# A routed-expert transformer layer on one core: row transposes two pairs ahead and behind the first products, weight steps and destinations on different steps, denominators on ScalarE

## The chip, the cores and the metric

The kernel runs on one core of a Trainium2 chip. The metric is the device time of one launch in microseconds (us). One launch computes the whole layer.

## The reference

The input is x of shape (2, 2048, 256), 4096 tokens of 256 channels. Two blocks follow each other, each with a residual and a layer norm.

```python
qkv = einsum('bnc,dc->bnd', x, w_qkv); agent = einsum('bnc,c->bn', q, w_conv1)
# softmaxes over channels and over tokens give one value row per batch
x = _layernorm(x + agent_tok * agent_v[:, None, :])
scores = softmax(x @ gate_w.T)                     # 8 experts
top_vals, top_idx = top_k(scores, 2)               # 2 per token, weights are the softmax values
h = x @ W1[e].T; y, g = split(h, 2); eo = (y * silu(g)) @ W2[e].T   # hidden 192
z = sum of weight * eo over the 2 chosen experts + shared gated MLP (hidden 384)
x = _layernorm(x + z)
```

## The kernel before, in words

**Stages.** The attention block and the first layer norm come first. Then seven of the eight groups of 512 tokens go through routing and the shared MLP (`group(g)`), while GpSimd scatters each token row twice into a DRAM table `rows_in` sorted by expert. Then comes the expert stage, which the change is about, then the last group's shared MLP and the second layer norm's end.

**The expert stage.** The sorted rows make 71 blocks of 128 rows, each of one expert, taken as 36 pairs j. `pairs(step)` calls each engine's own `step(i, at)` for i = 0 to 37; `at(d)` gives pair i + d if there is one. So the order of the work on an engine is the order of the statements in its `step`, and each engine's queue is strictly in order. Between the engines only semaphores order the work. The products are split into high and low parts, so a first product is six matmuls of a block and a second one five.

For one pair j the work is, with the lines of the kernel before:

- SyncE loads the rows of a block from `rows_in` into `xq` (L443). It reads the block's row number from SBUF with `row_of` (L434) first. `load_rows(j)` waits for `s_bxp`, that pair j - 4 has been transposed, and for `s_to`, that the destinations of the pairs that used the buffer have been computed (L439, L440). `xq` holds four pairs.
- TensorE transposes the rows: `block_transposes`, four transposes (L1085). ScalarE copies them to `bxhi` (`block_hi`, L747), VectorE subtracts to `bxlo` (`block_lo`, L1473).
- TensorE makes the first product, 12 matmuls (L1121). ScalarE takes Silu (L805), VectorE multiplies in two pieces (`bprod`, L1599 and L1601).
- TensorE transposes the products, three transposes (L1132, L1133). ScalarE copies them (`bhhi`, L808), VectorE subtracts in three pieces (L1606, L1608, L1610).
- TensorE makes the second product, 10 matmuls (L1152), into the one bank `bank_y`. ScalarE scales it by the row's weight into `by` (L823, twice), which is the evacuation. GpSimd scatters each block to `rows_out` (L648).

TensorE waits for `s_byev` (L1141) before the second product of pair j: the evacuation of pair j - 1 must be over, since `bank_y` is one buffer.

**The row weights** are computed for two pairs (a quad q, pairs 2q and 2q + 1) at once. `destinations(q)` on VectorE compares and subtracts (L1558, L1560, writes `below`), and forms the scatter's places (L1563, L1566, signals `s_to`). ScalarE takes Tanh of `below` (L812, signals `s_tanh`). `weights(q)` on VectorE is seven small instructions (L1572 to L1584), the first of them 1 - tanh, the denominators.

**Order before.** ScalarE in step i: copy of pair i + 1, Silu of i, product copy of i - 1, in even steps Tanh, evacuation of i - 2. TensorE: transposes of i + 1, first product of i, product transposes of i - 1, second product of i - 2. VectorE: `block_lo` of i + 1, in even steps `destinations`, in odd ones `weights`, products of i, subtractions of i - 1, then the tables of the expert blocks (i = 1, 2, 4, 5) and, from i = 19, statistics of the second layer norm (`MEASURED`, `SCALED`), which wait for the results that GpSimd adds by DMA (`xs<-rows_out`).

**The start.** `rest_ends` and `rest_rows` on VectorE (i = 1, 2) make the entries of a table (last instruction L1389). TensorE spreads it (`spread_table(1)`, L1037) in step 4, ahead of that step's first product.

Of the kernel before, what the change touches and what calls it, by code (L numbers as in the profile page):

```python
# [23 lines left out]
ALU = mybir.AluOpType  # L24
ACT = mybir.ActivationFunctionType
# [4 lines left out]
P = 128  # L30
# [18 lines left out]
PAIRS = NBK // 2  # L49
# [7 lines left out]
FULL = 16  # L57
# [16 lines left out]
def width(j):  # L74

    return 2 if 2 * j + 1 < BLOCKS else 1
# [18 lines left out]
def post_norm_layer(nc, x, w_qkv, w_kv_t, w_conv, gate_t, w1_t, w2_t, ws1_t, ws2_t, out):  # L95
# [3 lines left out]
    with ExitStack() as ctx:  # L99
        def sb(name, shape, dt=F32):  # L100
            return ctx.enter_context(nc.sbuf_tensor(name, shape, dt))
# [63 lines left out]
        weight = sb("weight", [P, 2, 4])  # L165
# [148 lines left out]
        def dot_at(kind, b, t):  # L314
# [6 lines left out]
                    30: (4, 0), 31: (4, 1), 36: (5, 0)}  # L321
        SCALED = {24: 0, 30: 1, 33: 2}
# [64 lines left out]
        def _(sp):  # L387
# [48 lines left out]
            def load_rows(j, known=None):  # L436

                if j >= 4:
                    sp.wait_ge(s_bxp, j - 3)  # L439
                    sp.wait_ge(s_to, (j - 4) // 2 + 1)  # L440
                for b in range(2 * j, 2 * j + width(j)):
                    r = known[b] if known else row_of(b)
                    sp.dma_start(xq[j // 2 % 2][:, b % 4], rows_in[bass.ds(r, P), :]).then_inc(s_ld[j % 4], 16)  # L443
# [5 lines left out]
            for j in range(4):  # L449
                load_rows(j)  # L450
            known = {b: row_of(b) for b in range(8, FULL)}
            pads = {4: range(0, 1), 6: range(1, 5), 7: range(5, E)}
            sp.wait_ge(s_ends, 1)
            for j in range(4, FULL // 2):
                for e in pads.get(j, ()):
                    r = sp.value_load(zrow[0:1, e:e + 1], min_val=0, max_val=ROWS - P)
                    sp.dma_start(rows_in[bass.ds(r, P), :], clear[:]).then_inc(s_pad, 16)
                load_rows(j, known)
# [3 lines left out]
            sp.wait_ge(s_tbl, 2)  # L462
            for j in range(FULL // 2, PAIRS):
                load_rows(j)
# [40 lines left out]
        def _(pool):  # L505
# [112 lines left out]
            ROUGH = {21: 0, 27: 1, 30: 2}  # L618
# [46 lines left out]
        def _(act):  # L665
# [133 lines left out]

            def step(i, at):  # L800
                if (j := at(1)) is not None and j > 1:
                    block_hi(j)
                if (j := at(0)) is not None:
                    act.wait_ge(s_bh, j + 1)
                    act.activation(bsg[j % 2][:, 0:width(j)], bank_h[j % 2][:, 0:width(j), H:F], ACT.Silu).then_inc(s_bsg, 1)  # L805
                if (j := at(-1)) is not None:
                    act.wait_ge(s_bhp, j + 1)
                    act.activation(bhhi[j % 2].rearrange("p (b k) t -> p b k t", b=2)[:, 0:width(j)],  # L808
                                   both_sides(width(j)), ACT.Copy).then_inc(s_bhhi, 1)
                if (j := at(0)) is not None and j % 2 == 0:  # L810
                    act.wait_ge(s_below, j // 2 + 1)
                    act.activation(tanh[:], below[:], ACT.Tanh, scale=0.5).then_inc(s_tanh, 1)  # L812
                if (j := at(-2)) is not None:
                    if j < BY_BLOCK:
                        act.wait_ge(s_by, results_signalled(j + 1))
                    if j >= 4:
                        act.wait_ge(s_st[j % 4], stored(j % 4, j))
                    act.wait_ge(s_weight, j // 2 + 1)
                    for b in range(width(j)):
                        if j >= BY_BLOCK:  # L820
                            act.wait_ge(s_by, results_signalled(j) + b + 1)
                        at_w = 2 * (j % 2) + b
                        ins = act.activation(by[j % 4][:, b * C:(b + 1) * C], result(j, b), ACT.Copy,  # L823
                                             scale=weight[:, j // 2 % 2, at_w:at_w + 1])
                        if j >= BY_BLOCK:
                            ins.then_inc(s_byev, 1)
                    if j < BY_BLOCK:
                        ins.then_inc(s_byev, 1)

                if i in FINISHED:  # L830
                    finish_tiles(halves(*FINISHED[i]))
# [30 lines left out]
        def _(pe):  # L862
# [240 lines left out]
            def step(i, at):  # L1103
                if (j := at(1)) is not None and j > 1:
                    block_transposes(j)
                if (j := at(0)) is not None:
# [17 lines left out]
                    if j == 0:  # L1124
                        places(LAST)
                if (j := at(-1)) is not None:
# [46 lines left out]
        def _(vec):  # L1173
# [394 lines left out]
            def weights(q):  # L1568

                low, exp = exps[:, 0], exps[:, 1]  # L1570
                vec.wait_ge(s_tanh, q + 1)
                vec.tensor_scalar(low, tanh[:], -1.0, 1.0, ALU.mult, ALU.add).then_inc(s_soft[0], 1)  # L1572
# [11 lines left out]
                vec.scalar_tensor_tensor(weight[:, q % 2], second[:, q % 2], 1.0, share[:, 1], ALU.add,  # L1584
                                         ALU.mult).then_inc(s_weight, 1)

            def step(i, at):
                if (j := at(1)) is not None:
                    if j > 1:
                        block_lo(j)  # L1590
                    if j % 2:
                        destinations(j // 2)
                if (j := at(0)) is not None:
                    if j % 2:
                        weights(j // 2)
# [17 lines left out]
                if i == 4:  # L1613
                    rows_of(1)
                if i == 1:
                    rest_ends()
# [116 lines left out]
```

## Time and profile before

| | us |
|---|---|
| median of three runs | 343.17 |
| lowest and highest | 340.47 and 343.73 |
| the profiled execution | 343.02 |
| its span, first to last instruction | 341.2 |

| engine | busy, us | share | instructions |
|---|---|---|---|
| PE (matmul) | 310.6 | 91% | 2190 |
| VectorE | 269.7 | 79% | 1101 |
| GpSimd | 206.0 | 60% | 241 |
| ScalarE | 191.3 | 56% | 424 |

The profiled execution takes 1.82 us more than its span. Busy shares are means over all stages; the expert stage runs from 167.3 us, the first L1121, to about 319 us, the end of the last L1152. In the rows "PEld" is TensorE's weight load, which overlaps the matmuls, and "PEclk" is the granted TensorE clock, 1.00 for full speed. A time in brackets is the engine's idle time before the row and what ended it.

### The profile page before, as it was taken

Reading aid. Unit: us, or ns where it says so; the run is one execution under the profiler, and the core shown is the slowest. Engines: PE = TensorE matmul, PEld = TensorE weight load, DVE = VectorE, ACT = ScalarE, POOL = GpSimd, SP = SyncE. Lnnn points to the kernel's source line nnn. Section 1 sums busy time; section 2 is a strip of 40 time slices with the busy share of each in tenths; the row PEclk is TensorE's granted clock in tenths of the full one; section 3 lists DMA queues with packets and bytes.
Section 4 is the critical chain, followed back from the end, with each engine's and each line's share of the span. In section 5 each row is a group of like instructions: output and inputs, shape, how many; then the busy total and the mean of one; then the engine's idle time right before and its main releaser. Section 6 shows DMA issues by size and latency. Waiting matters only on the chain.

```text
span 341.2 us, 7797 instructions
## 1 busy us (share of the span) xinstructions
PE 310.6 (91%) x2190; PEld 277.1 (81%) x2190; DVE 269.7 (79%) x1101; ACT 191.3 (56%) x424; POOL 206.0 (60%) x241
## 2 busy tenths in 40 slices
PE   3788799999999989999999999999899999998970
PEld 2465688779888879888898999999899999887860
DVE  2886679865889898975899877777689989789786
ACT  1035686737555454555455655565556588668563
POOL 4039750746777858876576445457656856776670
PEclk9979999999999999999999999999999999999997
DMA  6977520211192212173267544448997988975953
GB/s 224 369 257 242 160 65 0 82 50 64 66 252 68 80 48 79 52 193 98 98 211 226 151 133 139 127 130 193 254 189 193 246 195 189 246 223 147 353 193 123
DMA packets 31383, 54.63 MB, mean 160 GB/s; under 512 B 4880, under 2 KB 22544, under 8 KB 31344
## 3 DMA queue, kind: packets, MB, share of 16 engines
q1 hardware_dynamic: 23136, 29.82, 29.5%
q0 software_dynamic: 8208, 24.32, 25.3%
q8 instruction: 20, 0.33, 0.4%
q14 instruction: 19, 0.16, 0.2%
HBM read 29.73 MB, written 24.40 MB: 159 GB/s over the span
## 4 chain that ended last, share of the span: by engine, by line
PE 38%; DVE 26%; POOL 11%; DMA 10%; issue 6%; ACT 6%; SPq 3%; DVEq 0%; POOLq 0%; ACTq 0%
PE bank L1121 14%; PE bank L1152 8%; POOL rows_in L590 5%; DMA stage<-ws_t 4%; PE bank L1004 4%; PE bank L988 3%; PE bank L1085 3%; DVE xs L1249 3%; DVE mix L1452 3%; PE bank L1028 3%; DVE htlo L1458 2%; DMA stage<-rows_in 2%; DMA xs<-rows_out 2%; POOL w1lo L546 2%; PE bank L1132 2%
## 5 line engine op out<-in xcount | busy, mean ns | idle before, releaser
L648 POOL DMA_INDIRECT rows_out<-stage,place x71 | 69.4, 977 | 53.8 <-ACT stage L823 38.5
L590 POOL DMA_INDIRECT rows_in<-x,slot x64 | 64.8, 1013 | 44.1 <-DVE slot L1364 27.5
L1121 PE MATMUL bank<-w1hi,bx 128*128 x284 | 64.2, 347 | 1.7 <-DVE bx L1473 1.2
L1121 PEld LDWEIGHTS bank<-w1hi,bx 128*128 128x128 f32 x284 | 48.3, 188 | 3.0 <-issue 2.7
L805 ACT ACTIVATE stage<-bank 128x384 f32<-128x384 f32 (+1 forms) x36 | 17.5, 487 | 40.0 <-PE bank L1121 39.9
L823 ACT ACTIVATE stage<-bank,weight 128x256 f32<-128x256 f32 x71 | 30.2, 471 | 14.8 <-PE bank L1152 14.7
L1121 PE MATMUL bank<-w1lo,bx 128*128 x142 | 36.3, 336 | 0.0
L1473 DVE TENSOR_TENSOR bx<-bank,bx 128x512 fp32r<-128x512 f32 (+1 forms) x36 | 24.5, 684 | 12.2 <-ACT bx L747 11.6
L1028 PE MATMUL bank<-ws2hi,hthi 128*128 128x256 f32 x96 | 28.5, 297 | 3.6 <-DVE htlo L1458 2.4
L1004 PE MATMUL bank<-xthi,ws1hi 128*128 128x512 f32 x96 | 31.3, 407 | 0.0
L1004 PE MATMUL bank<-xtlo,ws1hi 128*128 128x512 f32 x96 | 29.9, 393 | 0.0
L1004 PE MATMUL bank<-xthi,ws1lo 128*128 128x512 f32 x96 | 29.8, 391 | 0.0
L739 ACT ACTIVATE mix<-bank 128x512 f32<-128x512 f32 x24 | 14.2, 590 | 26.3 <-PE bank L1004 26.3
L1028 PE MATMUL bank<-ws2lo,hthi 128*128 128x256 f32 x96 | 26.7, 278 | 0.0
L1028 PE MATMUL bank<-ws2hi,htlo 128*128 128x256 f32 x96 | 26.7, 278 | 0.0
L1189 DVE CUSTOM_DVE_ANT_0 junk<-xs,bank 128x256 f32<-128x256 f32 x64 | 22.8, 415 | 4.1 <-DMA xs<-x 2.9
L743 ACT ACTIVATE hthi<-mix 128x512 fp32r<-128x512 f32 x24 | 15.1, 628 | 19.4 <-DVE mix L1452 19.4
L1121 PEld LDWEIGHTS bank<-w1lo,bx 128*128 128x128 f32 x142 | 25.7, 188 | 0.0
L1028 PEld LDWEIGHTS bank<-ws2hi,hthi 128*128 128x128 f32 x96 | 18.1, 188 | 6.6 <-DVE htlo L1458 6.0
L1152 PE MATMUL bank<-w2hi,hthi 128*128 x71 | 22.7, 320 | 0.0
L747 ACT ACTIVATE bx<-bank 128x512 fp32r<-128x512 f32 (+1 forms) x36 | 21.2, 590 | 2.7 <-PE bank L1085 2.7
L1458 DVE TENSOR_TENSOR htlo<-mix,hthi 128x512 fp32r<-128x512 f32 x24 | 17.7, 739 | 6.0 <-ACT hthi L743 5.2
(251 smaller groups left out, 869.7 us busy)
## 6 DMA issues: line engine op xcount, KB each, us to landing
stage<-rows_in SPq DMA_DIRECT2D x71, 133.0 KB
xs<-rows_out POOLq DMA_DIRECT2D x12, 512.0 KB, 7.1
xs<-x SPq DMA_DIRECT2D x8, 512.0 KB, 8.6
out<-xs SPq DMA_DIRECT2D x7, 512.0 KB, 4.4
stage<-w_t SPq DMA_DIRECT2D x8, 384.0 KB, 4.0
rows_in<-clear SPq DMA_DIRECT2D x16, 133.0 KB
rows_out<-stage,place POOLq DMA_INDIRECT x71, 3.2
stage<-w_t SPq DMA_DIRECT2D x2, 512.0 KB, 3.9
```

The costliest lines, as they stand in the source:

```text
L590: pool.indirect_dma_start(rows_in[0:E * CAP, :], bass.IndirectOffsetOnAxis(slot[:, q * G + t, k:k + 1], 0), x2[q % 2][:, t, :], None).then ...
L648: pool.indirect_dma_start(rows_out[:, :], bass.IndirectOffsetOnAxis(place[:, 2 * j + b:2 * j + b + 1], 0), by[j % 4][:, b * C:(b + 1) * C] ...
L747: act.activation(bxhi[j % 2][:, 0:C * width(j)], bank_x[j % 2][:, 0:C * width(j)], ACT.Copy).then_inc(s_bxhi, 1)
L805: act.activation(bsg[j % 2][:, 0:width(j)], bank_h[j % 2][:, 0:width(j), H:F], ACT.Silu).then_inc(s_bsg, 1)
L823: ins = act.activation(by[j % 4][:, b * C:(b + 1) * C], result(j, b), ACT.Copy, scale=weight[:, j // 2 % 2, at_w:at_w + 1])
L1004: mm = pe.matmul(bank[:], w[:, k, o:o + P], xt[:, k, :], start=(a == 0), stop=(a == len(steps) - 1))
L1028: mm = pe.matmul(bank[:, (t % 2) * C:(t % 2 + 1) * C], ht[:, m, t * P:(t + 1) * P], w[:, m, :], start=(t % 2 == 0 and n == 0 and a == 0), ...
L1121: mm = pe.matmul(bank_h[j % 2][:, b, 0:F], bx[j % 2][:, (2 * b + k) * P:(2 * b + k + 1) * P], w[:, bass.ds(e, 1), k, :], start=(a == 0), s ...
L1152: mm = pe.matmul(result(j, b), ht, w[:, bass.ds(e, 1), :], start=(a == 0), stop=(a == len(steps) - 1))
L1189: vec.tensor_tensor_reduce(junk[:, nth % 2, :], xs[:, tile, :], row, 1.0, 0.0, ALU.mult, ALU.add, dst[:, b, t:t + 1]).then_inc(s_dot, 1)
L1458: vec.tensor_tensor(htlo[:, c, :], prod[buf(g, m)], hthi[:, c, :].bitcast(F32), ALU.subtract).then_inc(s_ht, 1)
L1473: vec.tensor_tensor(bxlo[j % 2][:, at], bank_x[j % 2][:, at], bxhi[j % 2][:, at].bitcast(F32), ALU.subtract).then_inc(s_bx, 1)
```

## The change

It touches the expert stage and nothing before it. On TensorE, ScalarE and VectorE the row transposes, `block_hi` and `block_lo` are for pair i + 2 in place of i + 1, and stand later in the step: on TensorE behind the first product, on ScalarE behind Silu, on VectorE behind the subtractions. `destinations(q)` moves behind `block_lo` in step 2q - 1, `weights(q)` to the head of step 2q. ScalarE's Tanh moves to step 2q - 1, and a second ScalarE instruction behind it forms 1 - tanh; VectorE's L1572 goes. `weight` has three buffers. SyncE reads the row numbers of a pair ahead of the waits. Two statistics, one `ROUGH` and one `SCALED` come a step later.

```diff
--- before.py
+++ after.py
@@ -162,7 +162,7 @@
         exps = sb("exps", [P, 2, 4, E])
         share = sb("share", [P, 2, 4])
         second = sb("second", [P, 2, 4])
-        weight = sb("weight", [P, 2, 4])
+        weight = sb("weight", [P, 3, 4])
         onesb = sb("onesb", [P, P], BF16)
         trib = sb("trib", [P, P], BF16)
         ln2t = sb("ln2t", [P, 5, NT])
@@ -318,8 +318,8 @@
 
         NEWTONS = [(0, 2 * G), (2 * G, 4 * G), (4 * G, 5 * G), (5 * G, 6 * G), (6 * G, 7 * G), (7 * G, NT)]
         MEASURED = {19: (0, 0), 20: (0, 1), 21: (1, 0), 22: (1, 1), 24: (2, 0), 25: (2, 1), 27: (3, 0), 28: (3, 1),
-                    30: (4, 0), 31: (4, 1), 36: (5, 0)}
-        SCALED = {24: 0, 30: 1, 33: 2}
+                    31: (4, 0), 32: (4, 1), 36: (5, 0)}
+        SCALED = {24: 0, 30: 1, 34: 2}
         FINISHED = {25: (0, 0), 26: (0, 1), 27: (1, 0), 28: (1, 1), 31: (2, 0), 32: (2, 1), 33: (3, 0), 34: (3, 1),
                     35: (4, 0), 36: (4, 1)}
         STATS = [(q, h) for q in range(NG) for h in range(2)]
@@ -433,35 +433,41 @@
 
                 return sp.value_load(brow[0:1, b:b + 1], min_val=0, max_val=ROWS - P)
 
-            def load_rows(j, known=None):
+            def rows_of(j):
+
+                return [row_of(b) for b in range(2 * j, 2 * j + width(j))]
+
+            def load_rows(j, rows):
 
                 if j >= 4:
                     sp.wait_ge(s_bxp, j - 3)
                     sp.wait_ge(s_to, (j - 4) // 2 + 1)
-                for b in range(2 * j, 2 * j + width(j)):
-                    r = known[b] if known else row_of(b)
-                    sp.dma_start(xq[j // 2 % 2][:, b % 4], rows_in[bass.ds(r, P), :]).then_inc(s_ld[j % 4], 16)
+                for b, r in enumerate(rows):
+                    sp.dma_start(xq[j // 2 % 2][:, (2 * j + b) % 4], rows_in[bass.ds(r, P), :]).then_inc(s_ld[j % 4], 16)
 
             sp.wait_ge(s_wlo, PIECES)
             for n in range(2):
                 sp.wait_ge(s_sc[n], 16 * K * G * ((FULL_AFTER + 1 - n) // 2))
             sp.wait_ge(s_tbl, 1)
             for j in range(4):
-                load_rows(j)
-            known = {b: row_of(b) for b in range(8, FULL)}
+                load_rows(j, rows_of(j))
+            known = [rows_of(j) for j in range(4, FULL // 2)]
             pads = {4: range(0, 1), 6: range(1, 5), 7: range(5, E)}
             sp.wait_ge(s_ends, 1)
             for j in range(4, FULL // 2):
                 for e in pads.get(j, ()):
                     r = sp.value_load(zrow[0:1, e:e + 1], min_val=0, max_val=ROWS - P)
                     sp.dma_start(rows_in[bass.ds(r, P), :], clear[:]).then_inc(s_pad, 16)
-                load_rows(j, known)
+                load_rows(j, known[j - 4])
+            sp.wait_ge(s_tbl, 2)
+            rows = rows_of(FULL // 2)
             for n in range(2):
                 sp.wait_ge(s_sc[n], 16 * K * G * NP)
             sp.wait_ge(s_pad, 16 * (IDLE + E))
-            sp.wait_ge(s_tbl, 2)
             for j in range(FULL // 2, PAIRS):
-                load_rows(j)
+                load_rows(j, rows)
+                if j + 1 < PAIRS:
+                    rows = rows_of(j + 1)
 
             results = rows_out[0:DUMMY].rearrange("(k b p j) c -> k b p j c", k=K, b=B, p=P)
 
@@ -615,7 +621,7 @@
 
             ADDS = {12: (0, 0), 13: (1, 0), 14: (0, 1), 16: (1, 1), 17: (2, 0), 19: (2, 1), 20: (3, 0), 22: (3, 1), 24: (4, 0),
                     26: (4, 1), 29: (5, 0), 31: (5, 1)}
-            ROUGH = {21: 0, 27: 1, 30: 2}
+            ROUGH = {21: 0, 27: 1, 31: 2}
 
             def scale_and_shift(n):
 
@@ -797,19 +803,27 @@
             def halves(q, h):
                 return range(q * G + 2 * h, q * G + 2 * h + 2)
 
+            def weight_terms(q):
+
+                act.wait_ge(s_below, q + 1)
+                act.activation(tanh[:], below[:], ACT.Tanh, scale=0.5).then_inc(s_tanh, 1)
+                act.wait_ge(s_tanh, q + 1)
+                act.activation(exps[:, 0], tanh[:], ACT.Copy, scale=-1.0, bias=1.0).then_inc(s_soft[0], 1)
+
             def step(i, at):
-                if (j := at(1)) is not None and j > 1:
-                    block_hi(j)
                 if (j := at(0)) is not None:
                     act.wait_ge(s_bh, j + 1)
                     act.activation(bsg[j % 2][:, 0:width(j)], bank_h[j % 2][:, 0:width(j), H:F], ACT.Silu).then_inc(s_bsg, 1)
+                if (j := at(2)) is not None:
+                    block_hi(j)
                 if (j := at(-1)) is not None:
                     act.wait_ge(s_bhp, j + 1)
                     act.activation(bhhi[j % 2].rearrange("p (b k) t -> p b k t", b=2)[:, 0:width(j)],
                                    both_sides(width(j)), ACT.Copy).then_inc(s_bhhi, 1)
-                if (j := at(0)) is not None and j % 2 == 0:
-                    act.wait_ge(s_below, j // 2 + 1)
-                    act.activation(tanh[:], below[:], ACT.Tanh, scale=0.5).then_inc(s_tanh, 1)
+                if i == 0:
+                    weight_terms(0)
+                if (j := at(1)) is not None and j % 2 == 0:
+                    weight_terms(j // 2)
                 if (j := at(-2)) is not None:
                     if j < BY_BLOCK:
                         act.wait_ge(s_by, results_signalled(j + 1))
@@ -821,7 +835,7 @@
                             act.wait_ge(s_by, results_signalled(j) + b + 1)
                         at_w = 2 * (j % 2) + b
                         ins = act.activation(by[j % 4][:, b * C:(b + 1) * C], result(j, b), ACT.Copy,
-                                             scale=weight[:, j // 2 % 2, at_w:at_w + 1])
+                                             scale=weight[:, j // 2 % 3, at_w:at_w + 1])
                         if j >= BY_BLOCK:
                             ins.then_inc(s_byev, 1)
                     if j < BY_BLOCK:
@@ -1101,8 +1115,6 @@
             pe.wait_ge(s_wlo, PIECES)
 
             def step(i, at):
-                if (j := at(1)) is not None and j > 1:
-                    block_transposes(j)
                 if (j := at(0)) is not None:
                     if j % 2 == 0 and j:
                         if 2 * j == FULL:
@@ -1123,6 +1135,8 @@
                     mm.then_inc(s_bh, 1)
                     if j == 0:
                         places(LAST)
+                if (j := at(2)) is not None:
+                    block_transposes(j)
                 if (j := at(-1)) is not None:
                     pe.wait_ge(s_bpr, j + 1)
                     if j >= 1:
@@ -1568,8 +1582,6 @@
             def weights(q):
 
                 low, exp = exps[:, 0], exps[:, 1]
-                vec.wait_ge(s_tanh, q + 1)
-                vec.tensor_scalar(low, tanh[:], -1.0, 1.0, ALU.mult, ALU.add).then_inc(s_soft[0], 1)
                 vec.wait_ge(s_soft[0], q + 1)
                 vec.reciprocal(low, low).then_inc(s_soft[1], 1)
                 vec.wait_ge(s_soft[1], q + 1)
@@ -1581,18 +1593,17 @@
                 vec.wait_ge(s_soft[3], q + 1)
                 vec.reciprocal(share[:, 1], share[:, 0]).then_inc(s_soft[5], 1)
                 vec.wait_ge(s_soft[5], q + 1)
-                vec.scalar_tensor_tensor(weight[:, q % 2], second[:, q % 2], 1.0, share[:, 1], ALU.add,
+                vec.scalar_tensor_tensor(weight[:, q % 3], second[:, q % 2], 1.0, share[:, 1], ALU.add,
                                          ALU.mult).then_inc(s_weight, 1)
 
             def step(i, at):
-                if (j := at(1)) is not None:
-                    if j > 1:
-                        block_lo(j)
-                    if j % 2:
-                        destinations(j // 2)
+                if i == 0:
+                    destinations(0)
+                if i == 1:
+                    weights(0)
+                if (j := at(1)) is not None and j % 2 and j > 1:
+                    weights(j // 2)
                 if (j := at(0)) is not None:
-                    if j % 2:
-                        weights(j // 2)
                     vec.wait_ge(s_bsg, j + 1)
                     used = width(j)
                     product = bprod[j % 2].rearrange("p (q t) -> p q t", t=P)[:, 0:2 * used - 1:2]
@@ -1612,6 +1623,10 @@
 
                 if i == 4:
                     rows_of(1)
+                if (j := at(2)) is not None:
+                    block_lo(j)
+                    if j % 2:
+                        destinations(j // 2)
                 if i == 1:
                     rest_ends()
                 if i == 2:
```

## Rows read from the trace of the kernel before

**Rows 1.** Windows: PE, PEld, DVE, ACT, POOL busy us (count), PEclk, DMA, GB/s

```profile
195.00:203.00 8.00, 8.00 (x60) 7.93 (x59) 6.00 (x24) 4.70 (x12) 3.84 (x4) 1.00 0.47 135
...
291.00:299.00 8.00, 6.79 (x52) 6.49 (x50) 5.52 (x23) 5.02 (x12) 5.65 (x6) 1.00 0.96 256
```

**Rows 2.** Timeline, TensorE, one step: start us, us, engine, line, operation, tiles

```profile
199.03 0.95 PE L1121 MATMUL bank<-w1hi,bx 128*128 x4
...
201.20 0.38 PE L1132 MATMUL bank<-ident,stage 128*128 128x128 f32 x2
...
201.44 0.36 PE L1152 MATMUL bank<-w2hi,hthi 128*128 x1
...
202.69 0.60 PE L1085 MATMUL bank<-ident,stage 128*128 128x128 f32 x4
...
203.05 0.94 PE L1121 MATMUL bank<-w1hi,bx 128*128 x4
```

**Rows 3.** Timeline, ScalarE, the same step

```profile
201.40 0.49 ACT L805 ACTIVATE stage<-bank 128x384 f32<-128x384 f32 x1 [1.20 <-PE bank L1121]
201.78 0.59 ACT L808 ACTIVATE hthi<-bank 128x512 fp32r<-128x512 f32 x1
202.26 0.23 ACT L812 ACTIVATE tanh<-below 128x32 f32<-128x32 f32 x1
202.89 0.84 ACT L823 ACTIVATE stage<-bank,weight 128x256 f32<-128x256 f32 x2 [0.40 <-PE bank L1152]
203.62 0.60 ACT L747 ACTIVATE bx<-bank 128x512 fp32r<-128x512 f32 x1
```

**Rows 4.** Timeline, VectorE, the same step and the next

```profile
200.23 0.69 DVE L1473 TENSOR_TENSOR bx<-bank,bx 128x512 fp32r<-128x512 f32 x1 [0.53 <-ACT bx L747]
...
200.91 0.18 DVE L1560 TENSOR_TENSOR below<-stage 128x32 f32<-128x32 f32 x1
...
202.46 0.41 DVE L1606 TENSOR_TENSOR htlo<-bank,hthi 128x256 fp32r<-128x256 f32 x1
...
203.18 0.29 DVE L1610 TENSOR_TENSOR hthi<-bank,hthi 64x128 fp32r<-64x128 f32 x1
...
204.86 0.17 DVE L1572 TENSOR_SCALAR exps<-tanh 128x32 f32<-128x32 f32 x1
...
206.19 0.42 DVE L1599 TENSOR_TENSOR stage<-bank,stage 128x256 f32<-128x256 f32 x1
```

**Rows 5.** Timeline, all engines, where TensorE stood at a wait in step 4

```profile
184.64 0.29 DVE L1610 TENSOR_TENSOR hthi<-bank,hthi 64x128 fp32r<-64x128 f32 x1
...
184.96 0.69 DVE L1473 TENSOR_TENSOR bx<-bank,bx 128x512 fp32r<-128x512 f32 x1
...
185.08 0.41 PE L1132 MATMUL bank<-ident,stage 128*128 128x128 f32 x2 [0.45 <-DVE hthi L1610]
...
185.33 0.27 PE L1133 MATMUL bank<-ident,stage 128*128 128x128 f32 x1
...
185.36 0.36 PE L1152 MATMUL bank<-w2hi,hthi 128*128 x1
...
185.64 0.60 ACT L808 ACTIVATE hthi<-bank 128x512 fp32r<-128x512 f32 x1 [0.48 <-PE bank L1133]
```

**Rows 6.** The chain that ended last (start, us), two pieces of it

```profile
181.10 0.22 DVE entry L1389
...
236.28 7.58 DMA stage<-rows_in
```

**Rows 7.** Waits in the expert stage: us in total, times, longest us

```profile
PEld bank L1085 <- DMA stage<-rows_in: 1.1, 1, 1.1
...
PE bank L1132 <- DVE hthi L1610: 2.3, 5, 1.2
...
DVE bst L1643 <- DMA xs<-rows_out: 2.1, 1, 2.1
...
PE bank L1121 <- DVE bx L1473: 1.2, 1, 1.2
```

## The prediction

> **What bounds the kernel now.** I read the windows first. In 195 to 203 us of the expert stage TensorE is busy for all of 8.00 us at clock 1.00, while VectorE has 6.00 and ScalarE 4.70 [rows 1]. So the middle of the stage runs at TensorE's pace, and what the other engines save there is worth nothing by itself. The timeline of one step gives that pace: the first product begins at 199.03 and the next step's at 203.05, so a step is 4.02 us [rows 2]. Only places where TensorE stands can be won back: 291 to 299 has 6.79 us of work in 8.00 [rows 1], and the waits name the rest, below.
>
> **What the reordering does to TensorE itself.** It issues the same 4 + 12 + 3 + 10 matmuls a step. I cost the order at nothing: the step is the sum of its blocks with no hole between them, and I see no gap at a change from transposes to products [rows 2]. Between "a little less" and "a little more" I have no row that says otherwise, so it is 0, plus or minus 0.02 us a step, 0.7 us over 36.
>
> **A step of the new order, counted from its first L1121 = 0.** The first product takes 2.17 us (199.03 to 201.20). Transposes are 0.11 apart and last 0.27 (L1132 twice is 0.38; L1133 alone 0.27 in [rows 5]). So L1085 of pair i + 2 runs 2.17 to 2.77, L1132 starts at 2.61, the three end at 3.10, and L1152 starts at 2.85 (0.24 behind L1132, as now) [rows 2].
> ScalarE: Silu L805 at 2.37 to 2.86 (201.40 to 201.89), the copy L747 from 2.81 (transposes' end 2.77 plus a hand-over of 0.04: 185.60 to 185.64 in [rows 5]) to 3.41, L808 at 3.30 (back to back instructions overlap by 0.11: L808 with 0.59 is followed after 0.48 by L812) to 3.89 [rows 3]. In a step without Tanh the evacuation L823 follows L1152 by 1.45 as now (201.44 to 202.89), 4.30 to 5.14.
>
> **The new wait, and what is behind it.** In every odd step i = 2q - 1 ScalarE's Tanh of quad q stands before the evacuation of pair i - 2 and needs `below`, which VectorE now computes last in the same step: behind L1606 to L1610, which wait for ScalarE's L808, and behind `block_lo`. Before, `below` was computed ahead of the products and Tanh (202.26) ran in a hole. Now, from [rows 4] and the spacing in [rows 5]: L1606 starts at about 3.94 (0.05 after L808), L1610 0.72 later at 4.66, L1473 0.32 later at 4.98, L1560 0.68 later at 5.66, and it ends at 5.84. Tanh runs 5.87 to 6.10. The new copy starts at 6.13. ScalarE has no copy of this size in the rows; the nearest is Tanh itself on the same 128x32 tile, 0.23 us [rows 3]. Less the overlap of 0.11 and rounded down for a copy, it holds the engine for 0.10 to 0.12; at the ends, 0 and 0.23. So L823 starts at about 6.25 and its pair ends at 7.09.
> Who waits for that: TensorE's second product of pair i - 1, in step i + 1, which may not overwrite `bank_y`. Its place is 4.02 + 2.85 = 6.87. Before, the evacuation ended at 4.70 (203.73) and the second product came at 6.43, a slack of 1.73 us [rows 2, 3]. The new delay of the evacuation is 6.25 - 4.30 = 1.95. The hand-over to TensorE costs 0.15 where it waits just for L1610 (184.93 to 185.08) and at most 0.43 to the L1152 behind (185.36) [rows 5]; I take the middle, 0.29. Stall: 7.09 + 0.29 - 6.87 = **0.51 us in every odd step**, 0.27 with a free copy and the short hand-over, 0.78 with both dear.
> Nothing hides it: the queue behind L1152 on TensorE is the next first product, and the chain starts again from that step's own L1121, so the stalls add. The even step absorbs its own lateness (Silu about 0.6 us late, evacuation over about 1.1 us into the next odd step). From i = 5 to 33 that is 15 steps: **+7.7 us** (4.1 to 11.7).
>
> The Trainium skill, "ScalarE: Activation LUTs", section "What ACT_TABLE_LOAD costs", prices an ACTIVATE with immediate scale and bias at 186 ns + 0.833 ns per element, with 93 ns of overlap, so 213 ns and 120 ns of engine time for 32 elements. No run here shows this copy yet; by the page's figure, an estimate, the stall would be 0.02 us longer and the 15 steps 8.0 us.
>
> **L1572 off VectorE** saves it 0.17 us in 18 steps [rows 4]. VectorE has 2 us of room in a pair of steps, so 0; at the end of the stage, where it is full, it is inside the terms below.
>
> **The start.** The entries of the second table end at 181.10 + 0.22 and are on the chain [rows 6]. In the new VectorE order `weights(1)` (204.86 to 206.19 is 1.33, less about 0.2 for L1572) and `block_lo(4)` (0.69) stand ahead of them [rows 4]: about 1.8 us later, and the first product of step 4 is behind `spread_table`. In return the wait of 0.45 at 185.08 goes [rows 5], since VectorE then has no long work ahead of those subtractions. **+1.3 us**, between 0 and 2. The step 3 stall is inside it.
>
> **What is won back.** TensorE waited 1.1 us for a row load [rows 7], of 7.58 us from issue to landing [rows 6]. In the new order the rows of pair j are needed 1.49 us earlier (4.02 - 2.17 - 0.36), the release by `s_to` falls at about the same time, SyncE has the row numbers at hand and issues sooner, and each pair of steps is 0.5 longer. I count the 1.1 as gone; the lower bound is that it stays. VectorE stood 2.1 us for the added results [rows 7] in step 30, ahead of `block_lo`; that gave the 1.2 us before L1121 and passed on as lateness to some of the five waits for L1610 (2.3 in all) [rows 7]. The statistics are now a step later and `block_lo` is two pairs ahead, so the 2.1 goes. In the last step `weights(17)` is no longer ahead of the last products: 0.5 of the 2.3. Together **-3.7 us** (-2 to -4.5).
>
> **Sum.** +7.7 + 1.3 - 3.7 = +5.3. The profiled execution took 343.0, 0.15 under the median of 343.17, so I make no allowance: **348.3 us**. With the ends of the stall alone 344.7 to 352.3.
>
> **Rivals.**
> A. *TensorE never feels the wait; the holes close* (faster). ScalarE's evacuation would have to be over by 6.58, that is the chain from L808 to L823 0.51 us shorter than I count, for instance because VectorE's small instructions overlap more. For it: half a microsecond is a small difference of two long sums. Against it: every link is a measured spacing. Then 343.0 + 1.3 - 3.7 = 340.6, and 339.3 if the start costs nothing. It decides at a stall of (3.7 - 1.3)/15 = 0.16 us: under that the kernel is faster. Chance 0.20.
> B. *Row loads come late*. In 291 to 299 the DMA engines are busy for 0.96 of the time [rows 1], and one load took 7.58 us. If SyncE's earlier issue gives nothing, a load that lands just in time now is 1.49 late, and TensorE is stopped in mid-step. With four such loads, 6.0 less the 2.0 that four stalls then swallow: 348.3 + 4.0 = 352.3. Chance 0.12.
> C. *The clock falls*. The clock kept 1.00 over 291 to 299 with 1.21 us of work missing in 8.00 [rows 1], so stalls of 0.5 us in 8.5 should leave it. If two pairs of steps ran at the lower level, 1.2 for 2.4 GHz, each 8.04 us of products would double: +16, 364 us. Chance 0.02. The Trainium skill, "TensorE: Matmul & The Clock Gate", section "A second HAM failure mode: psum-queue depth-cycling", tells of a kernel whose short idles between matmul groups made the clock oscillate, which is the pattern that this change brings; the trace so far does not bear it out.
> D. *The change does nothing to the bound*: stalls and holes even out or the old order's slack covers both, 343. Chance 0.06.
>
> **How the numbers follow.** Forecast 0.60, at 348.3 with its own range of 345 to 353. This kernel's measurement tells about 1% from no change, 339.7 to 346.6. Of the forecast's 0.60 I give 0.43 to over 346.6 and 0.17 to within. With B and C: slower 0.57. A is split evenly at 339.7 to 340.6: 0.10 same, 0.10 faster; with D: same 0.33. The range takes in A's upper part, D and most of B: 341 to 353.5, leaving out A's lower half, C and the tails.
>
> **What would show it.** In the profile after: Tanh waits about 2 us for L1560's successor, some 16 times, and TensorE's second product waits for the evacuation, about 0.5 us in every second step, which makes pairs of steps 8.5 us long against 8.04. In A the pairs stay 8.04 and no such wait shows. In B the transposes behind the first product wait for `stage<-rows_in` several times. In C a window of the stage has a clock under 1.00. The prediction is wrong if VectorE's `below` comes by 5.3 after the step's start, or if the evacuation does not stand behind Tanh.

## The result: 350.27 us against 342.15, slower

| | before | after |
|---|---|---|
| median, us | 342.15 (4 runs) | 350.27 (4 runs) |
| lowest and highest | 340.47 to 343.73 | 349.10 to 352.61 |
| ratio to before | | 1.0235, interval 1.0183 to 1.0287 |
| profiled execution and its span | 343.02, 341.2 | 352.61, 350.9 |

The runs of the two kernels do not overlap, so the kernel after is slower. Whether by more than 2% is open, since the interval goes from 1.8% to 2.9%. Forecast were 348.3 us and a range of 341 to 353.5. Ratios, here and below, compare fast runs alone with fast runs of the kernel before from the same session, and so are not quotients of the medians shown. The page of the kernel after, busy time first, then the chain that ended last by engine:

```profile
PE 317.6 (91%) x2190; PEld 280.8 (80%) x2190; DVE 269.6 (77%) x1083; ACT 192.9 (55%) x442; POOL 206.8 (59%) x241
...
PE 39%; DVE 28%; ACT 12%; DMA 8%; POOL 6%; issue 4%; SPq 2%; DVEq 0%; ACTq 0%
...
L809 ACT ACTIVATE tanh<-below 128x32 f32<-128x32 f32 x18 | 4.1, 230 | 36.0 <-DVE below L1574 36.0
```

TensorE has the same 2190 matmuls. VectorE has 18 instructions fewer and ScalarE 18 more, which is the moved denominator. The chain had 6% of ScalarE before and now has 12%. The last row is the forecast sign: all 18 Tanh instructions wait for `below`, 36.0 us in all, 2.0 us each.

The waits of the kernel after in the expert stage and what follows it (total us, times, longest us):

```profile
ACT tanh L809 <- DVE below L1574: 36.0, 18, 3.5
...
PEld bank L1166 <- issue: 7.2, 15, 0.7
...
PE bank L1166 <- ACT stage L837: 3.6, 14, 0.5
...
DVE bst L1658 <- DMA xs<-rows_out: 1.6, 1, 1.6
...
PEld bank L1146 <- issue: 1.1, 2, 0.9
...
PEld bank L1099 <- DMA stage<-rows_in: 0.8, 1, 0.8
```

L1166 is the second product, L837 the evacuation, L1146 the products' transposes. TensorE's weight loads stand 15 times, 7.2 us, ahead of the second product. The matmul row shows only 3.6 because a matmul's record (0.28 us) lasts longer than the 0.12 to the next one. Of the waits of [rows 7] the one of the first product (L1133 now) for `bx` is gone; the added results and a row load still cost a wait each, 1.6 and 0.8 us, at other places.

One odd step of the kernel after, ScalarE, VectorE and TensorE. Its first product begins at 199.47, the two steps after at 203.48 and 208.03:

```profile
203.33 0.42 DVE L1617 TENSOR_TENSOR htlo<-bank,hthi 128x256 fp32r<-128x256 f32 x1 [0.41 <-ACT hthi L821]
...
204.38 0.69 DVE L1487 TENSOR_TENSOR bx<-bank,bx 128x512 fp32r<-128x512 f32 x1
...
205.06 0.18 DVE L1574 TENSOR_TENSOR below<-stage 128x32 f32<-128x32 f32 x1
```

```profile
205.28 0.23 ACT L809 ACTIVATE tanh<-below 128x32 f32<-128x32 f32 x1 [1.99 <-DVE below L1574]
205.54 0.23 ACT L811 ACTIVATE exps<-tanh 128x32 f32<-128x32 f32 x1
205.68 0.82 ACT L837 ACTIVATE stage<-bank,weight 128x256 f32<-128x256 f32 x2
206.39 0.49 ACT L816 ACTIVATE stage<-bank 128x384 f32<-128x384 f32 x1
```

```profile
203.48 0.85 PE L1133 MATMUL bank<-w1hi,bx 128*128 x4
...
206.21 0.27 PE L1147 MATMUL bank<-ident,stage 128*128 128x128 f32 x1
206.75 0.38 PE L1166 MATMUL bank<-w2hi,hthi 128*128 x1 [0.26 <-ACT stage L837]
...
208.03 0.88 PE L1133 MATMUL bank<-w1hi,bx 128*128 x4
```

Counted from 199.47, Tanh starts at 5.81 (5.87 forecast), the evacuation at 6.21 (6.25) and it is over at 7.03 (7.09). The second product starts at 7.28 (7.38), 0.25 us behind it, where 0.29 was taken. In [rows 5] the second product starts 0.03 us after the last of the product transposes (185.33 to 185.36); here it comes 0.54 after (206.21 to 206.75). That 0.51 is the stall. The chain that ended last goes through it (start, us, what):

```profile
205.28 0.24 ACT tanh L809
205.68 0.83 ACT stage L837 x2
206.51 0.24 issue
206.75 1.44 PE bank L1166 x10
208.19 2.15 PE bank L1133 x12
210.36 0.49 ACT stage L816
210.85 0.54 ACT bx L753
211.39 0.50 ACT hthi L821
211.91 0.42 DVE htlo L1617
...
212.97 0.69 DVE bx L1487
213.87 0.24 ACT tanh L809
214.27 0.83 ACT stage L837 x2
```

It is a closed loop over TensorE, ScalarE, VectorE, ScalarE and TensorE, 8.59 us from Tanh to Tanh (205.28 to 213.87) for two steps, where [rows 2] have 4.02 for one, 8.04 for two.

### The profile page after: what moved, and what is told of

Its sections match the earlier page's. It is cut to its first block, busy times and chain, and to the rows that moved or that the text cites. A ratio compares the mean times of both kernels' runs of the same rounds, so it can differ in the third digit from the quotient of the medians.

```text
span 350.9 us, 7796 instructions
## 1 busy us (share of the span) xinstructions
PE 317.6 (91%) x2190; PEld 280.8 (80%) x2190; DVE 269.6 (77%) x1083; ACT 192.9 (55%) x442; POOL 206.8 (59%) x241
## 4 chain that ended last, share of the span: by engine, by line
PE 39%; DVE 28%; ACT 12%; DMA 8%; POOL 6%; issue 4%; SPq 2%; DVEq 0%; ACTq 0%
PE bank L1133 12%; PE bank L1166 7%; PE bank L1018 6%; PE bank L1042 4%; DMA stage<-ws_t 4%; PE bank L1002 4%; DVE htlo L1472 3%; DVE bx L1487 3%; ACT stage L837 3%; DVE mix L1466 2%; DMA x<-rows_out 2%; DVE xs L1263 2%; POOL rows_in L596 2%; POOL w1lo L552 2%; PE bank L1099 2%
## 5 line engine op out<-in xcount | busy, mean ns | idle before, releaser
L596 POOL DMA_INDIRECT rows_in<-x,slot x64 | 64.5, 1008 | 46.2 <-DVE slot L1378 29.6
L1133 PE MATMUL bank<-w1hi,bx 128*128 x284 | 62.2, 340 | 1.1 <-issue 1.1
L1133 PEld LDWEIGHTS bank<-w1hi,bx 128*128 128x128 f32 x284 | 48.3, 188 | 1.6 <-issue 1.5
L1133 PE MATMUL bank<-w1lo,bx 128*128 x142 | 36.3, 336 | 0.0
L837 ACT ACTIVATE stage<-bank,weight 128x256 f32<-128x256 f32 x71 | 30.0, 469 | 5.7 <-PE bank L1166 5.7
L1018 PE MATMUL bank<-xthi,ws1lo 128*128 128x512 f32 x96 | 30.3, 397 | 0.0
L745 ACT ACTIVATE mix<-bank 128x512 f32<-128x512 f32 x24 | 14.2, 590 | 28.9 <-PE bank L1018 28.8
L1166 PE MATMUL bank<-w2hi,hthi 128*128 x71 | 23.0, 323 | 3.7 <-ACT stage L837 3.6
L1133 PEld LDWEIGHTS bank<-w1lo,bx 128*128 128x128 f32 x142 | 25.7, 188 | 0.0
L1610 DVE TENSOR_TENSOR stage<-bank,stage 128x256 f32<-128x256 f32 (+1 forms) x36 | 15.0, 416 | 12.1 <-ACT stage L816 11.9
L809 ACT ACTIVATE tanh<-below 128x32 f32<-128x32 f32 x18 | 4.1, 230 | 36.0 <-DVE below L1574 36.0
```

The source lines that it names most:

```text
L596: pool.indirect_dma_start(rows_in[0:E * CAP, :], bass.IndirectOffsetOnAxis(slot[:, q * G + t, k:k + 1], 0), x2[q % 2][:, t, :], None).then ...
L1018: mm = pe.matmul(bank[:], w[:, k, o:o + P], xt[:, k, :], start=(a == 0), stop=(a == len(steps) - 1))
L1133: mm = pe.matmul(bank_h[j % 2][:, b, 0:F], bx[j % 2][:, (2 * b + k) * P:(2 * b + k + 1) * P], w[:, bass.ds(e, 1), k, :], start=(a == 0), s ...
L1166: mm = pe.matmul(result(j, b), ht, w[:, bass.ds(e, 1), :], start=(a == 0), stop=(a == len(steps) - 1))
L1610: vec.tensor_tensor(product, bank_h[j % 2][:, 0:used, 0:P], bsg[j % 2][:, 0:used, 0:P], ALU.mult)
```

## The experiments

All ratios are to the kernel before, with their 95% intervals. The columns on the right are worked out from each profile: the length of a pair of steps in the undisturbed middle, the time from the first first product (pair 0) to the last (pair 35), and the time from there to the end of the span.

| kernel | median us | ratio | pair of steps | pairs 0 to 35 | behind |
|---|---|---|---|---|---|
| before | 342.15 | | 8.04 | 144.4 | 29.5 |
| after | 350.27 | 1.0235 (1.0183 to 1.0287) | 8.57 | 150.0 | 30.7 |
| evacuation ahead of Tanh | 341.45 | 0.9959 (0.9922 to 0.9995) | 8.02 | 141.4 | 31.5 |
| denominators back on VectorE | 346.54 | 1.0112 (1.0047 to 1.0176) | 8.30 | 146.5 | 30.3 |
| two more copies | 353.63 | 1.0319 (1.0242 to 1.0395) | 8.80 | 153.5 | 30.1 |
| destinations early | 341.08 | 0.9938 (0.9896 to 0.9980) | 8.01 | 140.5 | 30.5 |
| weight steps as before | 340.42 | 0.9945 (0.9909 to 0.9982) | 8.01 | 140.0 | 30.9 |
| before, statistics later | 342.04 | 1.0011 (0.9979 to 1.0043) | 8.03 | 140.4 | 30.8 |
| before, row numbers early | 340.54 | 0.9969 (0.9930 to 1.0008) | 8.03 | 141.9 | 29.1 |
| destinations early, start, stores | 338.81 | 0.9911 (0.9878 to 0.9945) | 8.01 | 140.5 | 28.9 |
| steps as before, stores swapped | 337.97 | 0.9843 (0.9799 to 0.9887) | 8.01 | 139.5 | 29.3 |
| before, statistics later, stores swapped | 341.75 | 0.9955 (0.9924 to 0.9986) | 8.04 | 140.9 | 29.6 |
| before, stores swapped | 343.11 | 1.0008 (0.9971 to 1.0046) | 8.04 | 143.9 | 29.5 |

The theory was the loop above. Its rival was that the transposes' new place costs the time, on TensorE or through the row loads.

**Evacuation ahead of Tanh.** The order on ScalarE alone is changed.

```diff
-                if i == 0: weight_terms(0)
-                if (j := at(1)) is not None and j % 2 == 0: weight_terms(j // 2)
                 if (j := at(-2)) is not None:
                     ...                            # evacuation of pair i - 2
+                if i == 0: weight_terms(0)
+                if (j := at(1)) is not None and j % 2 == 0: weight_terms(j // 2)
```

> Theory (the evacuation stands behind Tanh's wait on ScalarE, and TensorE's second product waits for it): with the evacuation ahead of Tanh and the copy, pairs of steps fall from 8.55 to 8.04 us, TensorE's waits for the evacuation vanish, and the time is about 342 us (350.3 less 15 times 0.53), 340.5 to 343.5. Rival (the row transposes two pairs ahead and behind the first product cost the time on TensorE or through the row loads): nothing changes, 350, pairs 8.55.

Measured 341.45: as the theory said, and the rival falls. The transposes are where the change put them, and the pair of steps is 8.02 us. Tanh still waits, 16.0 us in all, but nobody stands behind it:

```profile
ACT tanh L809 <- DVE below L1574: 16.0, 18, 2.3
ACT stage L833 <- PE bank L1166: 12.8, 29, 1.5
```

The second row is the evacuation, L833 here, waiting for the second product again, as in the kernel before, and no longer the other way round.

**Denominators back on VectorE.** The copy behind Tanh goes and L1572 of the kernel before comes back at the head of `weights`; all else is as after.

> Theory: the copy of 1 - tanh is one link of the chain, worth 0.10 to 0.12 us of ScalarE in each of 15 odd steps; back on VectorE the pairs take about 8.43 and the time is 1.6 us lower, 348.7. If ScalarE's room covered the copy, or under the rival, 350.3 as after.

Measured 346.54, 3.7 us below the kernel after, where 1.6 was expected. The direction holds, and the size is off by more than a factor of two. ScalarE in an odd step shows why:

```profile
203.20 0.23 ACT L809 ACTIVATE tanh<-below 128x32 f32<-128x32 f32 x1 [1.99 <-DVE below L1572]
203.33 0.82 ACT L835 ACTIVATE stage<-bank,weight 128x256 f32<-128x256 f32 x2
```

Without the copy the evacuation starts 0.13 us after Tanh's start; with it 0.40 (205.28 to 205.68 above). The copy must wait for Tanh's end, so Tanh no longer overlaps what follows: 0.26 to the copy's start and 0.14 to the evacuation's. The price of the moved instruction is 0.27 us a pair, and the pairs fell by 0.27, from 8.57 to 8.30.

**Two more copies.** The opposite edit, a dose, in the kernel after:

```diff
                 act.activation(exps[:, 0], tanh[:], ACT.Copy, scale=-1.0, bias=1.0).then_inc(s_soft[0], 1)
+                for n in range(2):
+                    act.activation(dose[:, n], tanh[:], ACT.Copy, scale=-1.0, bias=1.0)
```

> Two more copies of the same size, whose results nobody uses, stand behind the first one and ahead of the evacuation. Theory: each holds the chain for 0.12 us, so pairs take 8.55 + 0.24 = 8.79 and the time rises by 3.6 us to 353.9. Rival: ScalarE is busy for 55% and has room, so 350.3.

Measured 353.63, and 8.80 us a pair. The first copy and the two that wait for nothing:

```profile
203.39 0.23 ACT L812 ACTIVATE exps<-tanh 128x32 f32<-128x32 f32 x1
203.52 0.33 ACT L814 ACTIVATE dose<-tanh 128x32 f32<-128x32 f32 x2
203.76 0.82 ACT L840 ACTIVATE stage<-bank,weight 128x256 f32<-128x256 f32 x2
```

They hold the engine for 0.12 us each (203.52 to 203.76 for two), and each lengthens the pair by 0.12. ScalarE is busy for 55% of the time, and yet it passed on the whole 0.12 us of each copy, because it was on the loop.

**Destinations early.** They stay in step 2q - 1 but go ahead of the subtractions.

```diff
                 if (j := at(0)) is not None:
                     ...                            # products of pair i
+                if (j := at(2)) is not None and j % 2:
+                    vec.wait_ge(s_bxhi, j + 1)
+                    destinations(j // 2)
                 if (j := at(-1)) is not None:
                     ...                            # subtractions of pair i - 1
                 if (j := at(2)) is not None:
                     block_lo(j)
-                    if j % 2:
-                        destinations(j // 2)
```

> The destinations of quad q stay in step 2q - 1 but stand ahead of VectorE's subtractions, behind a wait for the copied rows. Theory: Tanh can start about 4.1 us into the step in place of 5.87 and the evacuation is over by 5.5, under the 6.58 at which TensorE would wait: pairs 8.04, about 342 us. Rival: 350.

Measured 341.08. Here ScalarE's order is the one of the kernel after, copy included, and only VectorE's changed. Tanh's waits fall from 36.0 us to this:

```profile
ACT tanh L809 <- DVE below L1574: 3.1, 4, 2.0
```

So the loop is opened at either of two of its links, and each gives the whole loss back.

**Weight steps as before.** The two-ahead transposes stay, and Tanh, copy, destinations and weights go back to the steps they had.

> The kernel after, with destinations ahead of the products in even steps, Tanh and the copy in even steps and the weights in odd ones, as before; the transposes stay two pairs ahead and behind the first products. Theory: Tanh's input is ready before ScalarE gets there, so the chain is gone: pairs of steps 8.04 us, 341 to 342.5. Rival (the place of the transposes costs): 350, pairs 8.55.

Measured 340.42. Without the new steps of the weights the change is a gain, 0.9945; they are what turned it into a loss. What the transposes' place gives of this gain is not shown, since the later statistics, the early row numbers and ScalarE's copy are in this kernel too; their pairs of 8.01 us against 8.04 are worth 0.5 us over 18 pairs. Step 4 begins 14.9 us after step 0, as before (15.0), where the kernel after has 16.0: the late tables at the start came with the weight steps too.

**Statistics later alone**, in the kernel before:

```diff
-                    30: (4, 0), 31: (4, 1), 36: (5, 0)}
-        SCALED = {24: 0, 30: 1, 33: 2}
+                    31: (4, 0), 32: (4, 1), 36: (5, 0)}
+        SCALED = {24: 0, 30: 1, 34: 2}
...
-            ROUGH = {21: 0, 27: 1, 30: 2}
+            ROUGH = {21: 0, 27: 1, 31: 2}
```

> The kernel before with the statistics of group 4, the third rough root and the third scaling one step later, nothing else. Theory: VectorE no longer stands 2.1 us for the added results ahead of block_lo in step 30, and the step that took 5.47 us (31 to 32) falls to about 4.1; the time falls by 1 to 2 us if nothing gives it back, so 341 to 342. Other view: the stage's end is bound by VectorE's own work or by a load, then it is 0.

In its profile steps 31 to 34 take 4.02, 4.04, 3.80 and 3.69 us, where the kernel before has 5.47, 4.69, 4.33 and 3.68. These are the first products at the place where before had its 1.2 us wait [rows 7]:

```profile
292.56 0.94 PE L1121 MATMUL bank<-w1hi,bx 128*128 x4
...
296.58 0.94 PE L1121 MATMUL bank<-w1hi,bx 128*128 x4
...
300.62 0.94 PE L1121 MATMUL bank<-w1hi,bx 128*128 x4
```

The stage got 4.0 us shorter (140.4 against 144.4), but the kernel did not get faster: 1.0011, an interval that leaves room for 0.7 us of gain. Only 2.7 of the 4.0 lie in steps 30 to 34 (19.6 us against 22.2). Another 1.7 lie in steps 18 to 20, where the profile of before had its wait for a row load, which this edit does not touch; the other steps lost 0.4. Behind the stage 1.3 was given back, 30.8 us against 29.5. That would leave a gain of 1.4; that the timed runs show less stays open.

**Row numbers early alone**, SyncE's part of the change in the kernel before.

> The kernel before with SyncE's part alone: row numbers read ahead of the waits. Theory: the load of pair 20, which TensorE waits 1.1 us for, is issued 1 to 2 us sooner, the step of 5.12 us (18 to 19) falls to about 4.1; at most 1.1 us in all, 341 to 342.5.

Measured 340.54, ratio 0.9969, with an interval that holds 1. In its profile TensorE waits for no row load; but the same wait was 1.1 us in the profile of before, 0.5 in that of the kernel with swapped stores alone, and absent with the statistics later alone, which do not touch the loads. The gain of this part is not shown.

**What was given back behind the stage.** In the last experiments the first loads of the last group's results stand ahead of the store of group 3 in SyncE's queue.

```diff
-            store_groups(range(4))
+            store_groups(range(3))
             ...                                    # load_last(0), load_last(1)
-            store_groups([4])
+            store_groups([3, 4])
```

With the destinations early this was tried together with another order at the start (the tables ahead of `block_lo(4)`, `weights(1)` behind them):

> The early destinations again, with the tables of the second expert blocks ahead of block_lo(4) and of weights(1) in step 2, and the first loads of the last group's results issued ahead of the store of group 3. Theory: the first product of step 4 comes 1.0 to 1.8 us earlier after step 3 (5.5 us a step becomes about 4.2), and the end of the kernel about 0.5 us sooner: about 339.5, 1.5 less than the early destinations alone.

Measured 338.81. The start gave only 0.2 us, where 1.0 to 1.8 was expected: step 4 begins at 15.9 in place of 16.1. The end gave 1.6 us (28.9 against 30.5).

> The kernel after with the weight steps as before, and with the first loads of the last group's results ahead of the store of group 3. Theory: the stage is free of the chain (340.4 measured for that alone), and the earlier loads save what the kernel with early destinations seemed to gain at its end, 1 to 1.5 us: about 339.2. If the swap does nothing: 340.4.

Measured **337.97, ratio 0.9843**, the fastest kernel of the study, 1.6% under before, and 3.5% under the median of the kernel after. The waits for those loads, first in the kernel with the weight steps as before, then with the stores swapped:

```profile
DVE xs L1640 <- DMA x<-rows_out: 2.4, 1, 2.4
```

```profile
DVE xs L1640 <- DMA x<-rows_out: 0.8, 2, 0.5
```

The loads' issues on SyncE, in the same order: they follow the store that waits for group 3, then they go ahead of it.

```profile
303.66 7.67 SPq L485 DMA_DIRECT2D out<-xs  x2
311.57 4.09 SPq L480 DMA_DIRECT2D x<-rows_out  x4
```

```profile
309.08 2.49 SPq L480 DMA_DIRECT2D x<-rows_out  x4
311.61 4.70 SPq L485 DMA_DIRECT2D out<-xs  x2
```

> The kernel before with the statistics a step later and the swapped loads. The stage alone gained 4 us of steps with later statistics in the one profile and gave some back behind the stage. Theory: the give-back is the wait for the last group's results, so with the swap the gain shows: 340 to 341. Other view: the last results come when the last scatter lands, so no gain over 342.

Measured 341.75, ratio 0.9955, where 340 to 341 was expected and the statistics later alone had 1.0011. The two intervals still overlap: the two edits together gain about half a per cent over before, and the share of the swap is not told apart. In the profiles it is 1.2 us behind the stage, 29.6 against 30.8.

> The kernel before with the swapped loads alone. Theory: before, those loads were not late for VectorE, so nothing, 342 to 343; if they are the end's bound in any order, 1 us less.

Measured 343.11, ratio 1.0008, nothing, as expected: before, VectorE waited only 0.8 us for those loads. It is not that the stage ended later there. In the profiles of the kernels before and after alike, the first of the four loads is issued 2.26 us after the last pair's first product begins. What differs is how long the four issues take. Here they are in the kernel before:

```profile
313.96 2.80 SPq L474 DMA_DIRECT2D x<-rows_out  x4
```

With the store first they take 2.8 us here and 3.1 with the row numbers early alone, the two kernels with the old statistics, and 3.9 to 4.4 in all seven with the later statistics, the kernel after (4.24) among them. With the loads first they take 2.5 in all four kernels. So the profiles tie what the swap wins to the later statistics, not to the length of the stage; on the kernel after itself it was not tried. Why the issues are held up with the later statistics is not shown.

## Why the prediction was right

The forecast was +5.3 us on the profiled execution; the spans differ by 9.7. 2.9 of that lies ahead of the first product of the expert stage (167.3 against 170.2 us), in work that the change does not touch, and in the profiles of all these kernels that point lies anywhere from 165.8 to 170.5; this execution was also the slowest of its four. Without it the difference is 6.8, and the medians differ by 8.1. By the steps of the prediction, with "destinations early" as the kernel without the loop:

- **The new wait** was right in place, order and size: the stall of a pair was 0.51 forecast, and the pair is 0.53 longer. The other step of a pair does absorb its lateness but for some hundredths: it takes 4.01 to 4.14 in place of 4.02. From step 5 to 35 the loop cost 129.3 - 120.3 = 9.0 us, where 7.7 was forecast. The 14 even steps from 6 to 32 are longer by 7.2 in all, 0.52 each; the hundredths of the odd ones make 0.8. The fifteenth stall, in step 34, does not show (3.67 us against 3.71). In its place step 33 takes 5.19 us against 4.10: TensorE stands 1.14 us after its last product, ahead of step 34, and the profile names no engine for it (a row of its waits):

```profile
PE bank L1133 <- issue: 1.1, 1, 1.1
```

It stands there for 1.1 to 1.2 us in all three kernels that keep the loop and for at most 0.24 in the evacuation-first and early-destinations kernels. So it comes with the loop; what holds TensorE there stays open.

- **The copy** was right in the sum: from Tanh's start to the evacuation's it put 0.38 us, and it is 0.40. The price given for the copy alone, 0.10 to 0.12, was wrong, and with it the expectation of the experiment that took it away: it left out that ScalarE's next instruction starts before Tanh's end when no copy waits for Tanh. The copy's price is 0.27 us. By the Trainium skill, "ScalarE: Activation LUTs", section "What ACT_TABLE_LOAD costs", such a copy is worth an estimated 120 ns of engine time (186 ns and 0.833 ns for each of 32 elements, less 93 ns of overlap). The traces agree for each copy that waits for nothing, 0.12 us, and not for this one, 0.27. The prediction added 0.02 us to the stall by that figure; its sum already had 0.12 (6.13 to 6.25), so nothing was to be added.
- **The start** was +1.3 forecast; the first product of step 5 is 0.9 us later than before, counted from step 0. TensorE's wait for the table is there:

```profile
185.75 0.65 PE L1051 MATMUL bank<-ident,entry 128*128 128x56 f32 x4 [0.84 <-DVE entry L1403]
```

- **The order on TensorE itself** was put at 0, plus or minus 0.02 us a step. Without the loop a pair takes 8.01 us against 8.04, 0.015 less a step, inside that.
- **What is won back** was -3.7 forecast. Without the loop, steps 5 to 35 take 120.3 us against 124.7: -4.4, of which those hundredths are some 0.5. The part that came from VectorE's stand at the added results is confirmed by the statistics alone, 2.7 us in steps 30 to 34. The load wait varied from profile to profile, so its 1.1 was counted on a chance value.
- **Missed**: the time behind the stage, +1.3 (30.7 against 29.5). The prediction looked for no cost there. The loads of the last results stand behind the store of group 3, which waits for ScalarE; their four issues are held up (4.24 us against 2.80 before, above), and one load took 8.28 us from issue to landing (start, us, in the chain of the kernel after):

```profile
322.85 8.28 DMA x<-rows_out
```

- **The rivals.** A (TensorE never feels the wait) would have needed pairs of 8.04. B (late row loads) had one wait of 0.8 us. C: the clock stayed at 1.00 in a window of just such steps, with 8.29 us of work in 8.55 (row below). The Trainium skill, "TensorE: Matmul & The Clock Gate", section "A second HAM failure mode: psum-queue depth-cycling", tells of a kernel whose clock oscillated with short idles between matmul groups. This trace does not show that:

```profile
203.50:212.05 8.55, 8.29 (x60) 7.99 (x59) 6.04 (x23) 4.92 (x12) 3.84 (x5) 1.00 0.40 127
```

The parts add up: +0.9 + 9.0 - 4.4 + 1.3 = +6.8.

The mechanism was right; that the forecast time came within 2 us is in part luck. The misses of the terms have both signs (-0.4, +1.3, -0.7, +1.3). The sum also started from a run of 343.0, and the median of the kernel before was 342.15: from median to median the change cost 8.1 us where 5.3 was forecast.

## What to carry to other kernels

Before moving a small instruction into an engine with room, look at what stands behind it in that engine's queue and who waits for that. Here a 0.23 us Tanh, placed ahead of an evacuation and fed by the last work of the other engine's step, cost 9 us; the same instructions behind the evacuation, or fed earlier, cost nothing that shows. And when work moves in a stage, look at the DMA queue that feeds the next one: 1.2 to 1.6 us of the gain went, in the profiles, to loads issued behind a store that they did not depend on.

## What the runs showed of the hardware

On ScalarE a copy that waits by semaphore for the Tanh before it did not overlap it: 0.26 us start to start for 0.23 us instructions, against 0.12 to 0.14 where the second instruction waited for nothing. TensorE's second product, where it waited for ScalarE's evacuation, started 0.24 or 0.25 us after the evacuation's record ended, at all 15 such waits of the kernel after. Behind VectorE's signal in [rows 5] TensorE's transposes took 0.15.
